# First-pass scores of the last batch: one 512-wide product and a VectorE maximum in place of two 256-wide products, a ScalarE step and a fused VectorE step

## The chip, the core and the metric

The kernel runs on one core of a Trainium2 chip. Its engines work side by side, each through its own list of instructions in order, and meet at semaphores: TensorE (PE in the profile, with PEld for the loading of a product's stationary operand), VectorE (DVE), ScalarE (ACT), GpSimd (POOL) and SyncE (SP), which here starts the transfers between HBM and the on-chip memory SBUF. Products are written to PSUM, which has eight banks of 512 float32 columns for each of 128 partitions. The metric is the device time of one execution in microseconds (us).

## What is computed

Two residual layers act on x of 8 batches x 512 tokens x 256 columns. The first is a cross-attention to 64 context rows with a top-32 selection per row. The second is a transformer block: layer norm, self-attention over the 512 tokens of a batch with 16 heads of 16 columns, and then a mixture of 8 experts of which each token uses one. The change is in the self-attention:

```python
hn = _layernorm(x, ln1_g, ln1_b)
q = (hn @ wq + bq).reshape(b, s, NH, D).transpose(0, 2, 1, 3)
k = (hn @ wk + bk).reshape(b, s, NH, D).transpose(0, 2, 1, 3)
v = (hn @ wv + bv).reshape(b, s, NH, D).transpose(0, 2, 1, 3)
scores = jnp.einsum('bhqd,bhkd->bhqk', q, k) / jnp.sqrt(jnp.float32(D))
attn = jax.nn.softmax(scores, axis=-1)
o = jnp.einsum('bhqk,bhkd->bhqd', attn, v)
```

A softmax needs the largest score of each row before its exponentials. The kernel computes the scores twice: a first pass for the maxima alone, and a second one, turned around, whose products already contain minus the maximum.

## The kernel before, in words

**Stages.** Each of the 8 batches goes through an x part (the cross-attention) and a self-attention part; the x part of batch b+1 runs beside the self-attention of batch b. After all batches a second program block sorts the tokens by expert and runs the experts. The last batch (b = 7) has no x part of a next batch beside its self-attention.

**Tiles of the self-attention.** The 16 heads form 4 groups g of 4 heads. For each group, `first_pass` makes 16 tiles n (4 blocks t of 128 queries x 4 heads h), each 128 queries x 512 keys in one PSUM bank. `max_turn` turns the group's maxima (`nmax`), `max_out` on ScalarE copies them with a minus sign to `cT`, and SyncE moves them into one row of the stacked queries `qs` (`max_load`). `second_pass` makes 16 tiles of 128 keys x 512 queries with that row included, `exps` on ScalarE takes their exponentials into `pt`, and `heads_out` on PE multiplies them with the values into the bank `ob`, four heads side by side (rows `ob<-pt,v` of the profile, one group of products for each t).

**How a maximum is made.** The keys are stacked in `ks`. Besides them, `kd` holds differences: upper key minus lower key, for 256 pairs of keys (made by the "d" products of `projections`, stored to and loaded from HBM). A first-pass tile is two products: lower 256 keys from `ks` (line 786) and differences from `kd` (line 787). ScalarE's `upper_keys` (line 1023) writes the relu of the difference half to one of three SBUF buffers `over`; VectorE's `maxima` (line 1244) adds it to the lower half and takes the maximum of the 256 sums in one fused instruction followed by a short read of its accumulator. Lower + relu(upper - lower) is the larger of both keys. Its last semaphore frees the bank.

**Banks.** Four banks `fr0` to `fr3` serve all tiles of the self-attention in rotation: each product takes the next bank in the order of a table (`FR_TURN`), and PE waits until whoever reads that bank's previous tile has released it (`fr_slot`). First-pass tiles are released by VectorE, second-pass tiles by ScalarE's exponential.

**What sets the order.** A table of planned times (`AT`, `due`) places every step; `weave` merges the steps of one engine by these numbers. So each engine's order is fixed when the program is built, the same in every run, and a late step delays all that stands behind it on its engine. In the last batch, first-pass tiles of groups 0 and 1 stand among the last steps of batch 6 (its output projections `fo`, `wo`, the residual rows `z`, their statistics and the gate's logits on VectorE).

**Lines.** 613 is the helper through which PE's products are recorded, 814 `heads_out`, 1013 `exps`, 1023 `upper_keys`, 1244 `maxima`, 1255 and 1263 the reciprocal and the normalisation of a group's output (`rz`, `on`), 1273, 1279, 1285 and 1293 the z rows, their statistics and the logits.

Of the kernel before, what the change touches and what calls it, by code (L numbers as in the profile page):

```python
# [9 lines left out]
ALU = mybir.AluOpType  # L10
ACT = mybir.ActivationFunctionType
AX = mybir.AxisListType

P = 128
B, S, DM = 8, 512, 256
# [12 lines left out]
G = NH // 4  # L28
# [142 lines left out]
def due(b, kind, n=0):  # L171
    first, shift, stretch = PLACE[kind in X_PART][0], *PLACE[kind in X_PART][1][b]
    return b * PERIOD + first + shift + stretch * (AT[kind][n] - first)
# [62 lines left out]
def program(nc, x, ctxT, maskb, wqT, wk, wv, wo, cols, fwq, fwk, fwv, fwo, bo, gate_w, gate_b,  # L236
            w1b, w2t, b2, ident_in, dcon_in, out):
    ctx = ExitStack()
    with ctx:
# [6 lines left out]
        def sem(name):  # L246
            return ctx.enter_context(nc.semaphore(name))
# [31 lines left out]
        def sa(name, shape, dt=F32):  # L279
            return attn_space.enter_context(nc.sbuf_tensor(name, shape, dt))  # L280
# [41 lines left out]
        ks = sa("ks", [P, 8, S], F32R)  # L322
# [6 lines left out]
        nmax = sa("nmax", [P, 2, 4 * NT])  # L329
# [42 lines left out]
        xs_full, fr_full, o_full = sem("xs_full"), sem("fr_full"), sem("o_full")  # L372
# [50 lines left out]
        def fr_written(eng, b, kind, n):  # L423
            eng.wait_ge(fr_full, FR_TURN[b, kind, n] + 1)
# [5 lines left out]
        def fr_bank(b, kind, n):  # L430
            return fr[FR_TURN[b, kind, n] % NFR]

        def fr_signal(b, kind, n):
            return fr_emptied[FR_TURN[b, kind, n] % NFR]
# [4 lines left out]
        def before(b, t, back, per=NT):  # L439
            n = b * per + t - back  # L440
            return (n // per, n % per) if n >= 0 else None
# [169 lines left out]
        def _(pe):  # L611
            def mm(o, l, r, first=True, last=True):
                return pe.matmul(o, l, r, start=first, stop=last)  # L613
# [48 lines left out]
            def fr_slot(b, kind, n):  # L662
                turn = FR_TURN[b, kind, n]
                if turn < NFR:
                    pe.wait_ge(kv_copied[1], HP)
                wait(pe, fr_emptied[turn % NFR], turn // NFR)
                return fr[turn % NFR]
# [108 lines left out]
            def first_pass(b, g):  # L776
                for n in range(16):
                    t, h = n // 4, n % 4
                    yield due(b, "fs", 16 * g + n)
                    slot = SLOT[g]  # L780
                    if n == 0:
                        pe.wait_ge(stack_loaded[slot], STACK * (b * SLOT.count(slot) + SLOT[:g + 1].count(slot)))
                        pe.wait_ge(keys_loaded[g % 2], KEYS * (2 * b + g // 2 + 1))
                    o = fr_slot(b, "fs", 16 * g + n)
                    left, key = qs[:, 4 * slot + h, t * P:(t + 1) * P], 4 * (g % 2) + h
                    mm(o[:, 0:S // 2], left, ks[:, key, 0:S // 2])
                    mm(o[:, S // 2:S], left, kd[:, key, :]).then_inc(fr_full, 1)

# [63 lines left out]
            def gate(b, t):  # L852
# [3 lines left out]
                for k in range(KT):  # L856
# [6 lines left out]
                     for part in (x_turn, x_scores, weights_turn, x_values, y_turn, out_turn, out_proj, z_turn, gate)]  # L863
                  + [part(b, g) for b in range(B) for g in range(G)
                     for part in (first_pass, max_turn, second_pass, heads_out, heads_turn)])


        @block.scalar
        def _(act):
# [186 lines left out]
            def z_turned(b, t):  # L1056
                yield due(b, "zo", t)
                fr_written(act, b, "zT", t)
                for k in range(KT):
# [5 lines left out]
                  + [part(b, t) for b in range(B) for t in range(NT)  # L1065
                     for part in (x_turned, scores_out, exponent, weights_turned, y_norm, y_norm2, y_turned, out_turned,
                                  z_norm, z_turned)]
                  + [part(b, g) for b in range(B) for g in range(G) for part in (exps, upper_keys, max_out, o_out)])


        @block.vector
        def _(dve):
            v = nc.vector
# [161 lines left out]
            def maxima(b, g):  # L1235
                for n in range(16):
                    t, h = n // 4, n % 4
                    yield due(b, "nx", 16 * g + n)
                    last = before(b, g, 2, G)
                    if n == 0 and last is not None:  # L1240
                        fr_written(dve, last[0], "ct", last[1])
                    dve.wait_ge(relu_ready, 16 * (G * b + g) + n + 1)
                    rest = over[:, (16 * g + n + 64 * b) % NREL, :]
                    v.tensor_tensor_reduce(rest, fr_bank(b, "fs", 16 * g + n)[:, 0:S // 2], rest, 1.0, -BIG, ALU.add, ALU.max,  # L1244
                                           nmax[:, g % 2, 4 * h + t:4 * h + t + 1])\
                     .then_inc(fr_signal(b, "fs", 16 * g + n), 1)
# [40 lines left out]
            def gate_logits(b, t):  # L1287
                yield due(b, "lg", t)
                fr_written(dve, b, "gt", t)
                if b == 0 and t == 0:  # L1290
# [8 lines left out]
                     for part in (upper, lower, head_max, merge, threshold, mask, sum_both, denominator,  # L1299
                                  denominator_inverse, residual, y_stats, y_moments, z_rows, z_stats, z_moments,  # L1300
                                  gate_logits)]
                  + [pick(b, t, r, q) for b in range(B) for t in range(NT) for r in range(3) for q in range(4)]
                  + [part(b, g) for b in range(B) for g in range(G) for part in (maxima, head_inverse, normalise)])


# [453 lines left out]
```

## Time and profile before

| | |
|---|---|
| time of the runs (median of 3; lowest) | 1403.99 us; 1402.66 us |
| span of the profiled execution, which is the time it shows | 1443.4 us |
| PE busy | 1296.1 us (90%) |
| VectorE busy | 942.6 us (65%) |
| ScalarE busy | 854.2 us (59%) |
| GpSimd busy | 682.9 us (47%) |
| `upper_keys` relu, 128x256, 512 of them | 178.7 us |
| `maxima`, fused, 128x256, 512 of them | 198.0 us |

A busy time counts an engine's instructions over the whole span, and the span consists of stages with different limits. A row of the profile gives line, engine, operation, the tile written and the tiles read, how many instructions, and their time; behind it stands how long the engine sat idle before them and which engine released it. The granted clock is that of PE, 1.00 for 2.4 GHz and 0.50 for 1.2 GHz; a mean in between is a mix of the two. Of the 512 first-pass tiles the last batch has 64, which start on PE between 958.3 and 1018.2 us of the span. The second program block starts at about 1056 us.

### The profile page before, as it was taken

What the parts mean: (1) busy time and instruction counts of PE and PEld (TensorE: products, weight loads), DVE (VectorE), ACT (ScalarE), POOL (GpSimd) and SP (SyncE); (2) the same over time, 40 slices, a digit from 0 to 9 for tenths busy, and PEclk for the clock granted to TensorE, in tenths of its full rate; (3) what the DMA queues carried; (4) which work ended last, traced back from release to release, by engine and by line L of the source; (5) the groups of instructions that cost most, each with busy time, mean ns of one, the idle gap of its engine ahead of it and who ended that gap; (6) DMA issues with size and microseconds to landing.
All of it is one profiled execution on the core that took longest, in us unless ns stands there. A gap on an engine that the chain in (4) does not pass through costs nothing. (4 is left out here: it accounts for less than half of the span.)

```text
span 1443.4 us, 27529 instructions
## 1 busy us (share of the span) xinstructions
PE 1296.1 (90%) x7138; PEld 922.7 (64%) x7138; DVE 942.6 (65%) x6185; ACT 854.2 (59%) x2061; POOL 682.9 (47%) x816
## 2 busy tenths in 40 slices
PE   7868799999999999999999999989828888888886
PEld 6445665666667567576566666655417778877775
DVE  4878979987997996997998899444162222222221
ACT  2335588788697787878878879778611222222221
POOL 3566373553555456346356355320133556655553
PEclk9989999999999999999999999999857999999998
DMA  5210651641842663374274174185132552554451
GB/s 183 86 54 37 155 97 41 166 90 37 180 97 63 129 133 78 85 158 83 73 157 93 35 179 92 42 202 90 44 108 85 179 172 66 195 194 154 154 178 23
DMA packets 104988, 161.15 MB, mean 112 GB/s; under 512 B 35058, under 2 KB 58232, under 8 KB 100760
## 3 DMA queue, kind: packets, MB, share of 16 engines
q1 hardware_dynamic: 86760, 106.51, 31.6%
q0 software_dynamic: 18096, 53.19, 11.6%
q8 instruction: 45, 0.74, 0.2%
q14 instruction: 87, 0.71, 0.2%
HBM read 161.81 MB, written 46.53 MB: 144 GB/s over the span
## 5 line engine op out<-in xcount | busy, mean ns | idle before, releaser
L1013 ACT ACTIVATE pt<-fr 128x512 f32<-128x512 f32 x512 | 277.0, 617 | 25.7 <-PE fr L613 22.5
L1244 DVE CUSTOM_DVE_ANT_0 over<-fr,over 128x256 f32<-128x256 f32 x512 | 198.0, 419 | 85.8 <-ACT over L1023 79.2
L1023 ACT ACTIVATE over<-fr 128x256 f32<-128x256 f32 x512 | 178.7, 391 | 52.9 <-PE fr L613 48.5
L613 PE MATMUL fr<-qs,ks 128*128 128x512 f32 x512 | 189.1, 452 | 3.7 <-DMA qs<-cT 1.3
L613 PE MATMUL fr<-ks,qs 128*128 128x256 f32 x512 | 170.0, 350 | 7.7 <-DVE nmax L1244 3.7
L1358 POOL TENSOR_TENSOR m<-m,e 128x1024 f32<-128x1024 f32 x32 | 75.9, 2370 | 184.9 <-DVE m L1180 184.9
L613 PEld LDWEIGHTS fr<-qs,ks 128*128 128x128 f32 x512 | 87.1, 188 | 86.5 <-issue 50.5
L613 PE MATMUL fr<-kd,qs 128*128 128x256 f32 x512 | 137.0, 282 | 0.0
L814 PE MATMUL ob<-pt,v 128*32 128x512 f32 x1024 | 136.4, 605 | 0.6 <-ACT pt L1013 0.5
L613 PEld LDWEIGHTS fr<-ks,qs 128*128 128x128 f32 x512 | 97.1, 190 | 43.6 <-DVE nmax L1244 25.0
L613 PE MATMUL xs<-VW,pT 128*128 128x256 f32 x512 | 120.0, 389 | 1.8 <-issue 1.7
L613 PE MATMUL xs<-M,xnT 128*128 128x512 f32 x256 | 120.3, 592 | 0.2 <-ACT xnT L872 0.2
L1645 ACT ACTIVATE znT<-fr,col 128x128 f32<-128x128 f32 x78 | 31.5, 453 | 138.7 <-remote 76.9
L613 PEld LDWEIGHTS xs<-VW,pT 128*128 128x128 f32 x512 | 98.7, 196 | 16.2 <-issue 2.3
L613 PEld LDWEIGHTS fr<-kd,qs 128*128 128x128 f32 x512 | 97.9, 191 | 8.0 <-issue 4.8
L1627 PE MATMUL xs<-w2s,mid 128*128 128x256 f32 x320 | 76.8, 385 | 24.7 <-DVE mid L1577 23.9
L1157 DVE MAX8 lo<-lo 128x8 f32<-128x32 f32 x512 | 93.1, 183 | 0.0
L1158 DVE MAX8 nh<-nhi 128x8 f32<-128x32 f32 x512 | 92.4, 182 | 0.0
L1151 DVE MAX8 lo<-lo 128x8 f32<-128x32 f32 x512 | 92.4, 181 | 0.0
L1152 DVE MAX8 nh<-nhi 128x8 f32<-128x32 f32 x512 | 92.0, 181 | 0.0
L1155 DVE MATCH_REPLACE8 nhi<-nh,nhi 128x32 f32<-128x32 f32 x512 | 92.0, 180 | 0.0
L1154 DVE MATCH_REPLACE8 lo<-lo 128x32 f32<-128x32 f32 x512 | 91.8, 179 | 0.0
(211 smaller groups left out, 2943.7 us busy)
## 6 DMA issues: line engine op xcount, KB each, us to landing
parts_d<-parts SPq DMA_DIRECT2D x32, 512.0 KB, 4.2
ks<-parts_d SPq DMA_DIRECT2D x128, 128.0 KB, 3.9
qs<-parts_d SPq DMA_DIRECT2D x128, 128.0 KB, 4.1
xy_d<-xy SPq DMA_DIRECT2D x32, 256.0 KB, 4.0
kd<-diff_d SPq DMA_DIRECT2D x128, 64.0 KB, 4.0
xyf<-xy_d SPq DMA_DIRECT2D x32, 256.0 KB, 4.2
rows_d<-row SPq DMA_DIRECT2D x32, 256.0 KB, 3.4
diff_d<-diff SPq DMA_DIRECT2D x16, 256.0 KB, 2.3
```

The source lines that it names most:

```text
L613: return pe.matmul(o, l, r, start=first, stop=last)
L814: ins = pe.matmul(ob[VC * h:VC * h + VC, :], v32[:, t, 4 * g + h, :], pt[:, t % 2, h, :], start=(t == 0), stop=(t == NT - 1))
L1013: act.activation(pt[:, t % 2, h, :], fr_bank(b, "st", 16 * g + n)[:, :], ACT.Exp, scale=D ** -0.5)\
L1023: act.activation(over[:, (16 * g + n + 64 * b) % NREL, :], fr_bank(b, "fs", 16 * g + n)[:, S // 2:S], ACT.Relu)\
L1151: v.max(lo17[:, h, 1:9], lv[:, h, :])
L1152: ins = v.max(nh17[:, h, 0:8], nv[:, h, :])
L1154: v.match_replace(lv[:, h, :], lo17[:, h, 1:9], lv[:, h, :], -BIG)
L1155: ins = v.match_replace(nv[:, h, :], nh17[:, h, 0:8], nv[:, h, :], -BIG)
L1157: v.max(lo17[:, h, 9:17], lv[:, h, :])
L1158: ins = v.max(nh17[:, h, 8:16], nv[:, h, :])
L1244: v.tensor_tensor_reduce(rest, fr_bank(b, "fs", 16 * g + n)[:, 0:S // 2], rest, 1.0, -BIG, ALU.add, ALU.max, nmax[:, g % 2, 4 * h + t:4 * ...
L1627: ins = pe.matmul(EO[q][:, 0:DM], mid[:, q, f, :], w2s[:, q, f, :], start=(f == 0), stop=(f == FT - 1))
```

## The change

In the last batch alone, a first-pass tile is one product of 512 columns with all keys of `ks`; ScalarE's `upper_keys` is not issued; VectorE waits for the product itself and takes the maximum over the 512 columns out of the bank with a plain reduction. Batches 0 to 6 stay as they are. The difference products, their stores and the loads of `kd` remain in all batches, the last too, and so do the bank order and the places of all other steps. The changed kernel has 64 products and 64 weight loads fewer on PE, 64 activations fewer on ScalarE, and on VectorE 64 reductions for 64 fused instructions with their 64 accumulator reads. The waits for `over` buffers go with them.

```diff
@@ first_pass (PE)
                     left, key = qs[:, 4 * slot + h, t * P:(t + 1) * P], 4 * (g % 2) + h
+                    if b == B - 1:
+                        mm(o[:, :], left, ks[:, key, :]).then_inc(fr_full, 1)
+                        continue
                     mm(o[:, 0:S // 2], left, ks[:, key, 0:S // 2])
                     mm(o[:, S // 2:S], left, kd[:, key, :]).then_inc(fr_full, 1)
@@ ScalarE's steps
-                  + [part(b, g) for b in range(B) for g in range(G) for part in (exps, upper_keys, max_out, o_out)])
+                  + [part(b, g) for b in range(B) for g in range(G) for part in (exps, max_out, o_out)]
+                  + [upper_keys(b, g) for b in range(B - 1) for g in range(G)])
@@ maxima (VectorE)
+                    if b == B - 1:
+                        fr_written(dve, b, "fs", 16 * g + n)
+                        v.tensor_reduce(nmax[:, g % 2, 4 * h + t:4 * h + t + 1], fr_bank(b, "fs", 16 * g + n)[:, :],
+                                        AX.X, ALU.max).then_inc(fr_signal(b, "fs", 16 * g + n), 1)
+                        continue
                     dve.wait_ge(relu_ready, 16 * (G * b + g) + n + 1)
```

The order of instructions is shown at one place, the long run of first-pass tiles that ends group 2 and begins group 3. On PE before, around the turn of group 1's output (`ident,osb`), each bank takes two products of 256 columns:

```order
L613 MATMUL fr3<-ks,qs 128x256
L613 MATMUL fr3<-kd,qs 128x256
L613 MATMUL fr0<-ks,qs 128x256
L613 MATMUL fr0<-kd,qs 128x256
L613 MATMUL fr1<-ks,qs 128x256
L613 MATMUL fr1<-kd,qs 128x256
L613 MATMUL fr2<-ks,qs 128x256
L613 MATMUL fr2<-kd,qs 128x256
L616 MATMUL fr3<-ident,osb 128x128 x4
L613 MATMUL fr0<-ks,qs 128x256
L613 MATMUL fr0<-kd,qs 128x256
L616 MATMUL fr1<-ident,nmax 16x128
```

On PE now, at the same place:

```order
L613 MATMUL fr3<-ks,qs 128x512
L613 MATMUL fr0<-ks,qs 128x512
L613 MATMUL fr1<-ks,qs 128x512
L613 MATMUL fr2<-ks,qs 128x512
L616 MATMUL fr3<-ident,osb 128x128 x4
L613 MATMUL fr0<-ks,qs 128x512
L616 MATMUL fr1<-ident,nmax 16x128
```

The banks and the steps between are the same; each pair has become one product. On VectorE before, at the end of group 2's tiles and the start of group 3's (`rz` and `on` belong to group 1's output):

```order
L1244 ISA over,nmax<-fr1,over 128x256
L1244 ISA nmax 128x1
L1244 ISA over,nmax<-fr2,over 128x256
L1244 ISA nmax 128x1
L1255 RECIPROCAL rz<-fr3 128x16
L1263 TENSOR_TENSOR on<-fr3,rz 128x4x64
L1244 ISA over,nmax<-fr0,over 128x256
L1244 ISA nmax 128x1
L1244 ISA over,nmax<-fr2,over 128x256
L1244 ISA nmax 128x1
```

On VectorE now, at the same place:

```order
L1248 TENSOR_REDUCE nmax<-fr1 128x1
L1248 TENSOR_REDUCE nmax<-fr2 128x1
L1264 RECIPROCAL rz<-fr3 128x16
L1272 TENSOR_TENSOR on<-fr3,rz 128x4x64
L1248 TENSOR_REDUCE nmax<-fr0 128x1
L1248 TENSOR_REDUCE nmax<-fr2 128x1
```

Nothing has changed places; two instructions per tile have become one that reads the whole bank. On ScalarE before, at the end of group 1's exponentials (`pt`), the relus stand between and behind them:

```order
L1013 ACTIVATE pt<-fr3 128x512
L1013 ACTIVATE pt<-fr0 128x512
L1023 ACTIVATE over<-fr1 128x256
L1013 ACTIVATE pt<-fr2 128x512
L1023 ACTIVATE over<-fr3 128x256
L1013 ACTIVATE pt<-fr0 128x512
L1023 ACTIVATE over<-fr1 128x256
L1023 ACTIVATE over<-fr2 128x256
L1023 ACTIVATE over<-fr3 128x256
```

On ScalarE now, from the same exponentials to the first of group 2:

```order
L1016 ACTIVATE pt<-fr3 128x512
L1016 ACTIVATE pt<-fr0 128x512
L1016 ACTIVATE pt<-fr2 128x512
L1016 ACTIVATE pt<-fr0 128x512
L875 ACTIVATE osb<-ob 128x512
L875 ACTIVATE cT<-fr1 16x128
L1016 ACTIVATE pt<-fr1 128x512
```

Between the last exponential of group 1 and the first of group 2, ScalarE has only the copies of `osb` and `cT` left.

## Rows read from the trace of the kernel before

**Rows 1.** Busy time by stretch: us, busy time and count per engine, clock, DMA.
```profile
958.20:980.20 22.00, 19.29 (x114) 15.14 (x112) 15.61 (x79) 18.52 (x54) 6.31 (x15) 1.00 0.64 157
980.20:992.40 12.20, 11.99 (x65) 4.77 (x66) 0.00 (x0) 11.76 (x25) 0.00 (x0) 1.00 0.62 93
...
1000.00:1007.50 7.50, 6.78 (x49) 4.84 (x45) 5.67 (x31) 5.61 (x17) 0.00 (x0) 1.00 0.46 78
```

**Rows 2.** Waits, 958 to 1020.4 us; the last row 992.4 to 1000.1 alone.
```profile
DVE over L1244 <- ACT over L1023: 17.9, 21, 5.6
...
PEld fr L613 <- DVE nmax L1244: 6.4, 15, 0.8
...
PEld fr L616 <- DVE nmax L1244: 2.0, 3, 1.2
...
PEld fr L613 <- DVE nmax L1244: 1.2, 3, 0.6
```

**Rows 3.** VectorE and ScalarE by line and shape, 958 to 980.5: busy, mean | idle.
```profile
L1244 DVE CUSTOM_DVE_ANT_0 over<-fr,over 128x256 f32<-128x256 f32 x32 | 12.2, 422 | 5.1 <-ACT over L1023 4.5 <-PE fr L613 0.5
...
L1273 DVE TENSOR_TENSOR z<-fr,xyf 128x256 f32<-128x256 f32 x3 | 1.3, 425 | 2.2 <-PE fr L613 1.9 <-issue 0.3
L1279 DVE BATCH_NORM_STATS2 zstat<-z 128x6 f32<-128x256 f32 x3 | 1.3, 424 | 0.0
L1285 DVE BATCH_NORM_AGGREGATE zmv<-zstat 128x2 f32<-128x6 f32 x4 | 0.7, 178 | 0.0
L1293 DVE TENSOR_TENSOR logits<-fr,gb_b 128x8 f32<-128x8 f32 x4 | 0.6, 160 | 0.0
L1229 DVE TENSOR_TENSOR diff<-fr,diff 128x256 fp32r<-128x256 f32 x1 | 0.4, 394 | 0.0
...
L1023 ACT ACTIVATE over<-fr 128x256 f32<-128x256 f32 x32 | 11.1, 384 | 1.6 <-PE fr L613 1.2
```

**Rows 4.** Timeline of VectorE in the first batch: start, us, instruction.
```profile
116.84 0.68 DVE L1135 TENSOR_REDUCE mx<-nhi 128x16 f32<-128x512 f32 x1
117.44 0.19 DVE L1151 MAX8 lo<-lo 128x8 f32<-128x32 f32 x1
```

**Rows 5.** Timeline of VectorE in the run of first-pass tiles.
```profile
1003.53 0.42 DVE L1244 CUSTOM_DVE_ANT_0 over<-fr,over 128x256 f32<-128x256 f32 x1
...
1004.57 0.25 DVE L1255 RECIPROCAL rz<-fr 128x16 f32<-128x16 f32 x1
...
1005.20 0.42 DVE L1244 CUSTOM_DVE_ANT_0 over<-fr,over 128x256 f32<-128x256 f32 x1
```

**Rows 6.** VectorE by line and shape, whole run: 512 columns read from PSUM.
```profile
L1231 DVE SCALAR_TENSOR_TENSOR parts<-fr,col,parts 128x512 fp32r<-128x512 f32 x32 | 23.3, 732 | 7.4 <-ACT parts L873 7.4
```

**Rows 7.** Timeline of PE: the first product of stretch D.
```profile
1000.00 0.39 PE L613 MATMUL fr<-ks,qs 128*128 128x256 f32 x1
```

**Rows 8.** Timeline of VectorE: ends of the runs of maxima in the last batch.
```profile
958.35 0.43 DVE L1273 TENSOR_TENSOR z<-fr,xyf 128x256 f32<-128x256 f32 x1 [1.18 <-PE fr L613]
...
980.05 0.08 DVE L1244 DVE_READ_ACCUMULATOR2_ANT nmax<- 128x1 f32 x1
...
1000.96 0.42 DVE L1244 CUSTOM_DVE_ANT_0 over<-fr,over 128x256 f32<-128x256 f32 x1 [0.80 <-ACT over L1023]
...
1008.43 0.08 DVE L1244 DVE_READ_ACCUMULATOR2_ANT nmax<- 128x1 f32 x1
...
1010.16 0.09 DVE L1244 DVE_READ_ACCUMULATOR2_ANT nmax<- 128x1 f32 x1
...
1018.48 0.42 DVE L1244 CUSTOM_DVE_ANT_0 over<-fr,over 128x256 f32<-128x256 f32 x1 [1.84 <-ACT over L1023]
...
1019.86 0.08 DVE L1244 DVE_READ_ACCUMULATOR2_ANT nmax<- 128x1 f32 x1
```

**Rows 9.** Timeline of ScalarE: the second pass of group 2.
```profile
1009.64 5.92 ACT L1013 ACTIVATE pt<-fr 128x512 f32<-128x512 f32 x11
```

**Rows 10.** Busy time by stretch, one batch earlier; the clock stands third from the end.
```profile
755.00:760.00 5.00, 4.88 (x26) 4.46 (x26) 3.97 (x28) 4.22 (x13) 1.25 (x3) 0.66 0.09 30
```

## Prediction, written before the changed kernel was run

> **What bounds the kernel now.** I read the page first: TensorE (PE) is busy for most of the span, VectorE and ScalarE for less, but these are averages over stages with different limits, and the change touches one stage only: the self-attention of the last batch. There the VectorE line of the 40 slices thins out, since no further batch feeds it, while ScalarE stays high. So the next view is the table of busy time by stretch [rows 1]. I cut the stage by what PE's order holds. Stretch A, 958.2 to 980.2 us, has first-pass tiles of head groups 0 and 1 among the end of batch 6. B, 980.2 to 992.4, has only second passes. C, 992.4 to 1000.0, mixes seven second-pass tiles with first-pass tiles of group 2. D, 1000.0 to 1007.5, is a run of 16 first-pass tiles (groups 2 and 3). Then come E, a short mix, F, second pass alone, and G, the last six first-pass tiles, up to 1020. The reader is to see that ScalarE is nearly full in A and B (18.52 us of 22.00, 11.76 of 12.20) and less so in D (5.61 of 7.50), and that VectorE does 15.61 us in A and nothing in B.
>
> Third, the waits of the stage [rows 2]: VectorE waits 17.9 us for ScalarE's relu, but PE's weight loads wait for the maxima only 6.4 + 2.0 us. The first number looks like the prize; the second is nearer to what it is worth, since PE has four banks in rotation and runs ahead.
>
> **The change part by part.** Per tile, 64 tiles in all:
>
> PE issues one product of 512 columns in place of two of 256. The columns stay the same and the clock is full here, so I count no gain for PE; the first half is busy for 0.39 us [rows 7], which I also take for the whole until its bank can be read. The loads of kd and the difference products stay as they are, and so do all DMAs.
>
> ScalarE loses 64 relus of about 0.38 us [rows 3], 25 us, if it were the only limit.
>
> VectorE's fused add and maximum over 256 columns (422 ns [rows 3]) becomes a maximum over 512. What a busy engine pays is the distance of starts: three of the old ones span 1003.53 to 1004.57, 0.35 us each [rows 5], so a row's last 0.08 us overlaps the next. The trace has the same operation at the same length, reading SBUF: the reduction of 128x512 takes 0.68 us and the next instruction starts 0.60 us after it [rows 4]. So 0.60 us in place of 0.35, and a result after 0.68 us in place of relu (0.38), handoff and 0.50 (0.42 + 0.08).
>
> A PSUM source is the unknown. From below it costs nothing: z, 256 columns from PSUM, takes 425 ns and the statistics of the same width from SBUF 424 [rows 3]. From above, the 512-wide operation that reads PSUM takes 732 ns [rows 6], 0.05 us more; it has two more operands, so I take the lower, 0.60, and keep 0.65 for the range. The Trainium skill (VectorE: DVE Perf Modes, "The TRN2 errata") prices a PSUM source at 62 cycles over an SBUF source, which would make 0.065 us per tile and put the sum below at +5.9 us; the pair of 256-wide rows does not show it.
>
> **A.** VectorE's other work here is 3 z, 3 statistics, 4 aggregates, 4 logits and one difference [rows 3]. Less 0.08 us each for the overlap this is 3 x 0.345 + 3 x 0.344 + 4 x 0.10 + 4 x 0.08 + 0.31 = 3.1 us. With 32 x 0.60 = 19.2 it is 22.3 us, from z at 958.35 [rows 8]: without any idle the last maximum would end at 980.73, against 980.13 now, so +0.6. VectorE's waits for PE in A (0.5, and 2.2 less the 1.2 that lie ahead of that z) would make +2.1 if all stayed. I take the middle, +1.4. Most of it arises at the end of A, where nine reductions follow each other while PE needs their banks. The order of all engines is fixed, so PE enters B 1.4 us later. B has no work that changes and ScalarE full, so it hides nothing.
>
> **C, D and E.** In C PE waited three times for a maximum, 1.2 us in all [rows 2]. A bank's turn shortens there by about 0.38 + 0.50 - 0.68 = 0.2 us for each, more where the relu also stood behind an exponential; I take 0.7 us (bounds 0 and 1.2). D then starts at 999.3, and its first tile is ready 0.5 us later (0.39 and a handoff), 999.8 instead of 1000.96 [rows 7, 8]. Now the run: 16 x 0.60 + 0.63 for the reciprocal and the normalisation in its middle (1004.57 to 1005.20 [rows 5]) + 0.08 = 10.3 us, to 1010.1; before it ended at 1008.51 [rows 8], so +1.6. Two tiles of E follow at 0.60, to 1011.3 against 1010.25: +1.0, because E's old tiles were held up by exponentials on ScalarE. The sixth second-pass product of group 2 waits for that bank, and the exponentials of F run back to back from 1009.64 for 5.92 us [rows 9], so F passes the +1.0 on.
>
> **G.** The last four tiles took 1018.48 to 1019.94 [rows 8]. Now they need 4 x 0.60 + 0.08 = 2.5 us instead of 1.46, and start earlier by the relu and part of the exponential ahead of it, 0.4 to 1.0 us: +0.3 (0 to +0.6). What is late next is the turn of the maxima, its load to qs, the last 16 exponentials and all behind, and they are not touched.
>
> Sum: 1.4 + 1.0 + 0.3 = **+2.7 us**. Bounds of the waits: 0.6 + 0.5 + 0 = +1.1 and 2.1 + 1.7 + 0.6 = +4.4. About 50 tiles (32, 18, 3) lie in runs that VectorE limits, so each 0.01 us in the spacing moves the sum by 0.5 us; with 0.65 it is +5.2.
>
> The profiled span is 1443.4 us, 39.4 above the median 1403.99 us of the runs. The page does not say where those lie; I carry the difference over unchanged: 1446.1 us of span, 1406.7 us of time.
>
> **The rivals.**
> - *Slower, VectorE drains between reductions.* If each starts only when the last has ended, the spacing is 0.68 (or 0.73 by [rows 6]): 50 x 0.08 = +4.0, or 50 x 0.13 = +6.5, on top: 1410.7 to 1413.2 us. Against it stand the 0.60 of [rows 4]; for it, that no reduction here follows another reduction out of PSUM. It would exceed 2% (28 us) only at a spacing of 1.1 us, which no row comes near. The Trainium skill (VectorE: DVE Perf Modes, "The DRAIN you can't avoid") states that the next operation waits until the pipe is empty, and names instructions that are not held as an exception; by the rule alone it would be 1410.7 us, and the rows of both widths here overlap by 0.08 us.
> - *Faster, the relay is what counts.* If a reduction held VectorE for under 0.546 us, A and D would end no later than now and the shorter turn of a bank would be left over. At the old 0.35 all of PE's 8.4 us of waits [rows 2] would go at most: 1395.6 us, more likely 1398 to 1402. For it speaks that PE does wait for the maxima; against it that twice the columns have never come for under 0.60.
> - *The clock falls.* In the same kind of stretch one batch earlier, first-pass tiles with gaps of 0.2 to 0.4 us on PE, the granted clock averages 0.66 over 755 to 760 us [rows 10], that is 3.4 us at half of 2.4 GHz. With the reductions PE's gaps in A's end and in D grow to about 0.35 us per tile. While VectorE is the limit a slower PE is hidden; where it reaches into B or F, each such spell takes up to 1.7 us. Two spells: 1410.1 us.
> - *The change does nothing here,* because a load or ScalarE's exponentials hold the next stretch anyway: 1403 to 1405 us. Against it: no load is named among the waits of A to E.
>
> **How the numbers follow.** Forecast 0.50 (1405 to 1409); drains 0.14; relay 0.14; clock 0.14; nothing 0.08. The range 1400.5 to 1412.5 leaves out the better part of the relay case and the dear end of the drain case, about 0.16. A measurement of this kernel can tell some 2% from no change: the stage is 62 us of the run, 28 us is more than the 25 us of relu that leave, and a loss of 28 needs 1.1 us per tile. So faster by over 2% 0.01, within 2% 0.97, slower by over 2% 0.02.
>
> **What would show it.** In the new profile: the 128x512 reduction from fr at 0.68 to 0.73 us, with starts 0.60 to 0.65 apart in the nine of A and the sixteen of D; D's run ending some 10 us after its start instead of 7.5; B and F as long as before; ScalarE's busy time down by about 25 us and the last maximum 1 to 4 us later. Wrong if the starts are 0.35 or 0.9 apart, if the span from the last maximum on changes by more than a microsecond or two (the clock's spells may lie differently there), or if a load becomes what group 2 or 3 waits for.

## The result and the profile after

Ten executions of each kernel on one chip: 1409.35 us with the change (median), 1403.78 us before; ratio 1.0039, 95% interval 1.0022 to 1.0055, that is 3.1 to 7.7 us slower. One execution of each kernel, 6746.71 us before and 1862.11 us after, lies far from the rest and is not in the ratio. The forecast was 1406.7 us, +2.7. Sign and range (1400.5 to 1412.5) hold; the measured difference, 5.6 us, is about double the forecast. By 2% the kernel is the same; what follows is about the 5 us.

The profiled executions span 1443.4 us before and 1410.1 us after, which says nothing of the change: a second profile of before (run e5 below) spans 1395.1 us, and the 48 us between the two profiles of before lie almost all in the second program block, behind the attention. So I compare stretches of the last batch, counted from one row that stands ahead of every changed instruction of VectorE: the third-last z of batch 6 ([rows 8], 958.35 us; after the change 962.96 us). The 4.6 us between the two are no price of the new code: they are there at the first reciprocal of batch 0 (197.2 us before, 202.1 after), up to which the granted clock is 0.94 and 0.92, and run e9 below, as quick as before, has its row at 962.48 us too.

The page after, busy time and relu's line:

```profile
PE 1296.3 (92%) x7074; PEld 922.5 (65%) x7074; DVE 958.3 (68%) x6121; ACT 835.2 (59%) x1997; POOL 682.1 (48%) x816
...
L1026 ACT ACTIVATE over<-fr 128x256 f32<-128x256 f32 x448 | 156.7, 391 | 50.0 <-PE fr L613 46.2
```

ScalarE's relus fall from 512 to 448. Its busy time falls by 19.0 us (854.2 before), VectorE's grows by 15.7 (942.6 before). The change did what its words say: ScalarE got lighter and the kernel longer.

The new maximum (L1248), all 64: duration min/median/max in ns, what it waited for, and who waited for it (us, times):

```profile
L1248 DVE TENSOR_REDUCE nmax<-fr x64: 656/680/693, 963.5 to 1031.1; 128x1 f32<-128x512 f32 x64
...
  PE fr L613: 9.6, 8
...
  PEld fr L613: 9.9, 26
  PEld fr L616: 2.8, 3
```

PE's weight loads now wait 9.9 + 2.8 us for maxima, against 6.4 + 2.0 [rows 2], and 26 times instead of 15. Timeline of VectorE in stretch A after the change (start, us, instruction, idle before it):

```profile
962.96 0.42 DVE L1282 TENSOR_TENSOR z<-fr,xyf 128x256 f32<-128x256 f32 x1 [1.18 <-PE fr L613]
...
967.81 0.42 DVE L1282 TENSOR_TENSOR z<-fr,xyf 128x256 f32<-128x256 f32 x1 [1.13 <-PE fr L613]
...
972.22 0.42 DVE L1282 TENSOR_TENSOR z<-fr,xyf 128x256 f32<-128x256 f32 x1 [1.07 <-PE fr L613]
...
975.83 2.49 DVE L1248 TENSOR_REDUCE nmax<-fr 128x1 f32<-128x512 f32 x4 [0.20 <-PE fr L613]
...
978.64 7.86 DVE L1248 TENSOR_REDUCE nmax<-fr 128x1 f32<-128x512 f32 x13 [0.24 <-PE fr L613]
986.82 0.69 DVE L1248 TENSOR_REDUCE nmax<-fr 128x1 f32<-128x512 f32 x1 [0.32 <-PE fr L613]
...
987.61 1.29 DVE L1248 TENSOR_REDUCE nmax<-fr 128x1 f32<-128x512 f32 x2
```

Thirteen reductions follow each other in 7.86 us: (7.86 - 0.68) / 12 = 0.60 us from start to start. The stretch, 962.96 to 988.90 us, is 25.9 us long; by [rows 8] it was 21.8. The same view for the rest of the stage:

```profile
1001.58 0.26 DVE L1264 RECIPROCAL rz<-fr 128x16 f32<-128x16 f32 x1 [12.69 <-PE fr L616]
...
1005.14 3.48 DVE L1248 TENSOR_REDUCE nmax<-fr 128x1 f32<-128x512 f32 x5 [1.06 <-PE fr L613]
1009.05 4.87 DVE L1248 TENSOR_REDUCE nmax<-fr 128x1 f32<-128x512 f32 x8 [0.42 <-PE fr L613]
1013.84 0.24 DVE L1264 RECIPROCAL rz<-fr 128x16 f32<-128x16 f32 x1
...
1014.46 5.46 DVE L1248 TENSOR_REDUCE nmax<-fr 128x1 f32<-128x512 f32 x9
1020.19 0.69 DVE L1248 TENSOR_REDUCE nmax<-fr 128x1 f32<-128x512 f32 x1 [0.27 <-PE fr L613]
1026.61 1.29 DVE L1248 TENSOR_REDUCE nmax<-fr 128x1 f32<-128x512 f32 x2 [5.73 <-PE fr L613]
1029.29 2.49 DVE L1248 TENSOR_REDUCE nmax<-fr 128x1 f32<-128x512 f32 x4 [1.39 <-PE fr L613]
```

The sixteen tiles of D run from 1009.05 to 1014.46 + 7 x 0.60 + 0.68 = 1019.3 us, 10.3 us (7.55 before, [rows 8]).

Busy time by stretch, once more the second profile of before, then after. The rows, with bounds rounded to 0.1 or 0.2 us, are A, B (to the first reciprocal of the last batch), C to E (to the 58th maximum), F with G (to the last maximum), and a stretch that the prediction left out, here H: from the last maximum to the reciprocal of group 3. The clock is third from the end of a row (1.00 is 2.4 GHz, 0.5 would be 1.2 throughout).

```profile
958.60:980.00 21.40, 19.33 (x113) 15.04 (x111) 15.44 (x79) 18.12 (x54) 6.30 (x15) 1.00 0.57 138
980.00:992.60 12.60, 12.40 (x68) 5.13 (x69) 0.04 (x1) 12.10 (x25) 0.00 (x0) 1.00 0.64 95
992.60:1010.20 17.60, 16.07 (x94) 9.70 (x92) 11.32 (x56) 14.50 (x40) 0.00 (x0) 1.00 0.42 71
1010.20:1019.90 9.70, 9.38 (x56) 4.17 (x56) 2.24 (x12) 8.65 (x20) 0.00 (x0) 1.00 0.00 0
1019.90:1033.70 13.80, 10.97 (x57) 4.23 (x56) 0.71 (x3) 9.24 (x19) 0.00 (x0) 1.00 0.18 58
```

```profile
962.90:988.90 26.00, 22.48 (x82) 13.68 (x79) 22.92 (x47) 8.81 (x22) 6.28 (x15) 0.87 0.68 150
988.90:1001.60 12.70, 12.58 (x68) 5.11 (x68) 0.02 (x1) 12.26 (x26) 0.00 (x0) 1.00 0.48 78
1001.60:1020.90 19.30, 17.36 (x67) 7.54 (x65) 17.33 (x30) 6.32 (x13) 0.00 (x0) 0.96 0.36 61
1020.90:1031.80 10.90, 10.25 (x51) 3.94 (x49) 3.77 (x6) 7.64 (x15) 0.00 (x0) 0.91 0.00 0
1031.80:1047.60 15.80, 11.70 (x57) 4.77 (x57) 0.68 (x2) 9.09 (x19) 0.00 (x0) 0.89 0.16 52
```

In A and in C to E ScalarE's and VectorE's columns have changed places: 18.1 of 21.4 us and 15.4 before, 8.8 and 22.9 of 26.0 after. And three things were not in the forecast: two waits of 1.1 us ahead of z's, a clock below 1.00 in four of the five rows, and H longer by 2 us though nothing in it changed.

### The profile page after: what moved, and what is told of

Its sections match the earlier page's. It is cut to its first block and busy times, and to the rows that moved or that the text cites. A ratio compares the mean times of both kernels' runs of the same rounds, so it can differ in the third digit from the quotient of the medians.

```text
span 1410.1 us, 27209 instructions
## 1 busy us (share of the span) xinstructions
PE 1296.3 (92%) x7074; PEld 922.5 (65%) x7074; DVE 958.3 (68%) x6121; ACT 835.2 (59%) x1997; POOL 682.1 (48%) x816
## 5 line engine op out<-in xcount | busy, mean ns | idle before, releaser
L1253 DVE CUSTOM_DVE_ANT_0 over<-fr,over 128x256 f32<-128x256 f32 x448 | 173.4, 418 | 68.3 <-ACT over L1026 61.7
L1026 ACT ACTIVATE over<-fr 128x256 f32<-128x256 f32 x448 | 156.7, 391 | 50.0 <-PE fr L613 46.2
L613 PE MATMUL fr<-ks,qs 128*128 128x256 f32 (+1 forms) x512 | 177.7, 372 | 8.9 <-DVE nmax L1253 3.3
L613 PE MATMUL fr<-kd,qs 128*128 128x256 f32 x448 | 120.3, 283 | 0.0
L613 PEld LDWEIGHTS fr<-kd,qs 128*128 128x128 f32 x448 | 86.3, 193 | 7.8 <-issue 4.8
L1359 POOL TENSOR_TENSOR e<-s,mx 128x1024 f32<-128x1024 f32 x32 | 60.9, 1903 | 62.7 <-issue 36.9
L1161 DVE MAX8 lo<-lo 128x8 f32<-128x32 f32 x512 | 90.2, 176 | 0.0
L1155 DVE MAX8 lo<-lo 128x8 f32<-128x32 f32 x512 | 90.2, 176 | 0.0
L1156 DVE MAX8 nh<-nhi 128x8 f32<-128x32 f32 x512 | 89.7, 175 | 0.0
L1162 DVE MAX8 nh<-nhi 128x8 f32<-128x32 f32 x512 | 89.5, 175 | 0.0
L1159 DVE MATCH_REPLACE8 nhi<-nh,nhi 128x32 f32<-128x32 f32 x512 | 89.1, 174 | 0.0
L1381 POOL TENSOR_TENSOR m<-m,rden 128x1024 f32<-128x1024 f32 x32 | 60.9, 1903 | 47.8 <-DVE rden L1205 47.8
```

Source lines behind the costliest of these rows:

```text
L1026: act.activation(over[:, (16 * g + n + 64 * b) % NREL, :], fr_bank(b, "fs", 16 * g + n)[:, S // 2:S], ACT.Relu)\
L1155: v.max(lo17[:, h, 1:9], lv[:, h, :])
L1156: ins = v.max(nh17[:, h, 0:8], nv[:, h, :])
L1159: ins = v.match_replace(nv[:, h, :], nh17[:, h, 0:8], nv[:, h, :], -BIG)
L1161: v.max(lo17[:, h, 9:17], lv[:, h, :])
L1162: ins = v.max(nh17[:, h, 8:16], nv[:, h, :])
```

## The experiments

Three theories stood against each other. V: VectorE's 0.60 us per maximum sets the loss. L: the loads of xyf that landed late do. K: the granted clock does. All runs are in one table, with lengths in us of the stretches just named, read from VectorE's timeline of each run's profile, A from the start of the third-last z, "last z" how long after that the last z of batch 6 starts, "stage" A to G together. Half clock is the length of a stretch times twice what its clock lacks to 1.00. The ratio is to before on the same chip, 95% interval behind it.

| run | last z | A | B | C to E | F, G | stage | H | half clock in A / H | ratio |
|---|---|---|---|---|---|---|---|---|---|
| before | 7.8 | 21.8 | 12.6 | 17.5 | 9.7 | 61.6 | 13.9 | 0 / 0 | |
| e5 before again | 7.0 | 21.3 | 12.6 | 17.5 | 9.7 | 61.1 | 13.9 | 0 / 0 | 0.9994 (0.9978 to 1.0011) |
| after | 9.3 | 25.9 | 12.7 | 19.3 | 10.9 | 68.8 | 15.8 | 6.8 / 3.4 | 1.0039 (1.0022 to 1.0055) |
| e1 after again | 9.0 | 25.6 | 12.7 | 19.0 | 10.2 | 67.5 | 16.7 | 6.8 / 6.8 | 1.0033 (1.0013 to 1.0052) |
| e2 groups 0, 1 | 7.5 | 23.6 | 12.7 | 17.9 | 9.7 | 63.8 | 14.5 | 3.4 / 3.4 | 1.0033 (1.0015 to 1.0052) |
| e3 groups 2, 3 | 7.1 | 21.3 | 12.6 | 19.0 | 10.2 | 63.1 | 14.5 | 0 / 3.4 | 1.0033 (1.0015 to 1.0052) |
| e4 half maximum | 8.3 | 19.6 | 13.1 | 15.3 | 9.7 | 57.6 | 14.6 | 0 / 0 | 0.9994 (0.9975 to 1.0014) |
| e6 every second | 7.2 | 22.7 | 12.7 | 19.1 | 10.3 | 64.8 | 14.2 | 0 / 3.4 | 1.0044 (1.0029 to 1.0059) |
| e7 without kd | 6.9 | 24.4 | 12.7 | 19.0 | 10.2 | 66.3 | 15.1 | 3.4 / 3.4 | 1.0033 (1.0014 to 1.0051) |
| e8 doubled | 8.1 | 24.9 | 12.7 | 20.8 | 10.5 | 69.0 | 14.0 | 0 / 0 | 1.0048 (1.0030 to 1.0065) |
| e9 seven tiles | 7.6 | 22.0 | 12.6 | 17.2 | 9.7 | 61.5 | 13.9 | 3.4 / 0 | 0.9993 (0.9975 to 1.0011) |
| e10 relu kept | 8.8 | 26.2 | 12.3 | 20.7 | 10.7 | 69.9 | 15.1 | 0 / 3.4 | 1.0064 (1.0045 to 1.0083) |
| e11 filler | 7.8 | 23.8 | 12.7 | 19.0 | 10.2 | 65.7 | 13.9 | 3.4 / 0 | 1.0020 (1.0005 to 1.0035) |

A time resolves some 0.2% here, 2 to 3 us; C to E repeats within 0.3 us where the code of groups 2 and 3 is the same. So most readings go by stretches. They are those of one execution each: in e1 stage and H are 9 us longer than before, but the profiled execution, 1412.64 us, is the longest of its twelve, whose median is 1405.93.

**e1, the changed kernel again.** No edit.

> The changed kernel once more, for a second profile. In the first one the stage, counted from the third-last z of batch 6 (start 962.96 us) to the last maximum (end 1031.78), was 68.8 us long, against 61.6 before, and 4.2 of the 7.2 us more arose up to the last maximum of group 1. Theory V (VectorE's own 0.60 us per maximum sets the loss): the same stretches again within 0.5 us, so 25.9 us up to the last maximum of group 1 and 68.8 in all; 1.003 to 1.006 of the time before. Theory L (the two waits of 1.1 us for z's in that stretch are for loads of xyf that landed 7.6 us after their issue in the first profile, against 6.2 before, by chance): 24 to 25 us there, other z waits. Theory K (the granted clock, at half for 6.8 + 3.4 us inside the stage, sets it): the length follows the time at half clock of this execution.

The loss is there again: 1.0033. C to E agrees within 0.3 us. F and G are 10.2 us at full clock, 10.9 with a clock of 0.91 in the first profile: that spell cost 0.7 us there and 0.3 at the end of E. The last z is late again (9.0), so theory L is neither confirmed nor dropped by this run.

**e2 and e3, the change in two halves.**

```diff
-                    if b == B - 1:
+                    if b == B - 1 and 16 * g + n in NEW:
                         mm(o[:, :], left, ks[:, key, :]).then_inc(fr_full, 1)
                         continue
```

NEW is 0 to 31 in e2, 32 to 63 in e3; ScalarE's relus and VectorE's fused maxima of the other tiles stay.

> The change for head groups 0 and 1 of the last batch alone (32 tiles); groups 2 and 3 keep relu and the fused maximum. Theory V: the profile's +4.2 us of this stretch, nothing behind it: 1408.0 us, ratio 1.003. By the forecast's own step A: +1.4 us, ratio 1.001. Theory L: between the two, and different from execution to execution. If ScalarE's relief were worth something: at or under 1.000.

> The change for head groups 2 and 3 alone; groups 0 and 1 as before. Forecast's steps C to G: +1.3 us, ratio 1.001. By the profile of the changed kernel: +1.8 up to the end of E and +1.2 in F and G, so +3.0 us, ratio 1.002. Theory K: the +1.2 in F and G is there only if the clock falls in this stretch. The sum of this run and the one on groups 0 and 1 should give the +5.5 us measured for the whole change, if the parts add up.

Against a mean stage of 61.4 us in the two profiles of before, e2 is 2.5 us longer, 2.0 of it in A, and e3 1.7 us, 1.5 in C to E and 0.5 in F and G. In e2 the last z came 7.5 us after the third-last, as it did before, and A cost 2 us instead of over 4. The two times are each 1.0033, as much as the whole, but their intervals (2.1 to 7.3 us) hold what the stages with H show, 3.1 and 2.3 us; the times can't say how the loss is shared, the stretches can.

**e4, the maximum over half the columns.** The upper half of the keys is left out of it.

```diff
-  v.tensor_reduce(nmax[:, g % 2, 4 * h + t:4 * h + t + 1], fr_bank(b, "fs", 16 * g + n)[:, :],
+  v.tensor_reduce(nmax[:, g % 2, 4 * h + t:4 * h + t + 1], fr_bank(b, "fs", 16 * g + n)[:, 0:S // 2],
                   AX.X, ALU.max).then_inc(fr_signal(b, "fs", 16 * g + n), 1)
```

> The change with the maximum taken over the first 256 of the 512 columns: the upper half of the keys is left out of the maximum (so the exponent's shift is not the row's maximum). One product of 512 columns on PE, no relu on ScalarE, and VectorE at about 0.33 us per tile (a 256-wide operation of 0.42 us less the overlap of 0.08), which is no more than before. Theory V: the loss goes and the shorter relay is left over: 1396 to 1402 us, ratio 0.995 to 0.999. Theory K or L (the loss has nothing to do with VectorE's 0.60 us): still 1.002 to 1.004.

Its maximum, all 64, and a run of thirteen of them on VectorE's timeline:

```profile
L1253 DVE TENSOR_REDUCE nmax<-fr x64: 392/416/426, 959.1 to 1015.7; 128x1 f32<-128x256 f32 x64
```

```profile
971.27 4.43 DVE L1253 TENSOR_REDUCE nmax<-fr 128x1 f32<-128x256 f32 x13 [0.24 <-PE fr L615]
```

(4.43 - 0.42) / 12 = 0.33 us from start to start. With everything else as in the changed kernel, A is 19.6 and C to E 15.3 us: the stage is 3.8 us shorter than before. So the shorter relay is worth something, and the loss of the change hangs on the 0.60 us. Theory L alone falls here: the last z comes 8.3 us behind the third-last, and yet the loss is gone. Theory K alone is not tested by it, since PE's clock is full throughout the stage; it falls with C to E, which is 1.5 us longer at full clock in e1, e3, e7 and e11. As an estimate, a straight line between this run (0.33 us, 57.6) and e11 (0.60 us, 65.7) meets before's 61.4 at 0.33 + 0.27 x 3.8 / 8.1 = 0.46 us. The time, 0.9994, is above theory V's range and no gain that can be told from none; the stage with H, 3.1 us shorter, would be 0.9978, which the interval holds.

**e5, before against before.** No edit.

> The kernel before, unchanged, timed against itself: what a difference of nothing looks like, and a second profile of before. Ratio 1.000, its interval about 0.002 to either side; if the ratio comes out 0.3% away from 1, the 0.3 to 0.4% of the change cannot be told from the choice of executions. Stage from the third-last z of batch 6 to the last maximum: 61.7 us in the first profile of before (21.9 up to the last maximum of group 1, then 12.5, 17.6 and 9.7). Theory L: the two z's behind the first follow it by 7.0 to 9.3 us also here, by the loads of that execution. Theory K: no spell at half clock inside the stage.

0.9994, 0.9978 to 1.0011: the ratios of 1.0033 and more are not the choice of executions.

**e6, every second tile.** NEW is 1, 3, 5 to 63.

> The change for every second tile of the last batch (32 of 64, in all four groups): VectorE pays 0.60 and 0.35 us in turn, 0.475 in the mean, ScalarE relu of half the tiles. From the run with half the columns (0.334 us per maximum, stage 57.6 us) and the changed kernel (0.60 us, 67.5 us, of which 1.2 us late loads) a straight line gives break-even with before (61.7 us) at about 0.45 us: theory V says a stage of 61.5 to 63.5 us, ratio 1.000 to 1.001. If the relay alone counted, every tile without relu would gain: under 61 us and under 1.000.

64.8 us, longer than the straight line allows. A (22.7 us) lies half way between before and e2 or e11, and so does D's run (8.7 us, against 7.55 before and 10.3 with all tiles changed): half the tiles cost half the loss. C to E is as long as with all tiles changed, but 0.8 us of it is a delay of group 2's first product on PE, against the reciprocal that opens C, that no other profile has. The profile names no one that PE waits for:

```profile
998.66 0.36 PE L615 MATMUL fr<-ks,qs 128*128 128x256 f32 x1 [0.57 <-issue]
```

Whether the mixture brings this delay is not shown, nor why the time, 1.0044, lost as much as with all tiles. The line of e4 runs through kernels with one kind of tile, and a mixture does not lie on it.

**e7, without the loads of kd that nothing reads any more.**

```diff
-  for r, part in enumerate((0, 1, 0, 1)):
+  for r, part in enumerate((0, 1, 0, 1) if b < B - 1 else ()):
       sp.dma_start(kd[D * r:D * r + D, 4 * (g % 2):4 * (g % 2) + 4, :].bitcast(F32), diff_rows(part))\
```

> The changed kernel without the 16 loads of kd in the last batch (64 KB each), which nothing reads any more. Four of them go out 5 us ahead of the third-last z of batch 6, when all 16 DMA engines are busy. Theory L: the loads of xyf that the last two z's wait for land earlier, the last of these z's comes 7 to 8 us behind the third-last (9.3 and 9.0 in the two profiles of the changed kernel), and the stretch up to the last maximum of group 1 is 23 to 24.5 us instead of 25.6 to 25.9; about 1 us in the time, ratio to before 1.002 to 1.003. If these loads have nothing to do with it: 25.6 us or whatever the execution draws, ratio 1.003 to 1.004.

After the change the last two z's wait for PE by the profile, but PE's product for the last z had ended by 970.7 and this z starts at 972.22; what ended with the wait is the load of xyf. Loads of xyf and of kd around the third-last z (times of issue and time to landing, us), after the change:

```profile
L590 SPq DMA_DIRECT2D xyf<-xy_d x2: 338/354/370, 962.2 to 964.5; - x2
...
DMA to landing us min/median/max: 5.5/6.6/7.6
```

```profile
L559 SPq DMA_DIRECT2D kd<-diff_d x4: 425/426/426, 957.8 to 959.2; - x4
...
DMA to landing us min/median/max: 6.2/6.4/6.6
```

In e7, and kd in e5:

```profile
L592 SPq DMA_DIRECT2D xyf<-xy_d x2: 338/354/370, 963.0 to 965.3; - x2
...
DMA to landing us min/median/max: 3.3/4.2/5.2
```

```profile
L559 SPq DMA_DIRECT2D kd<-diff_d x4: 425/426/426, 953.5 to 954.9; - x4
...
DMA to landing us min/median/max: 3.3/3.6/3.9
```

After the change the second load was issued at 964.5 and landed 7.6 us later, at 972.1; the z starts at 972.22. Without the kd loads it landed after 5.2 us, and the last z came 6.9 us behind the third-last, somewhat sooner than theory L had it (7 to 8). That A's 24.4 us lie in that theory's range (23 to 24.5) is luck: at A's end PE is at half clock, and VectorE waits there for 1.30 and 0.46 us where it waits for 0.32 in e11. Busy time by stretch and VectorE's wait in e7:

```profile
983.20:988.20 5.00, 4.89 (x15) 3.72 (x15) 3.22 (x6) 2.07 (x5) 0.00 (x0) 0.66 0.27 41
```

```profile
985.61 0.69 DVE L1254 TENSOR_REDUCE nmax<-fr 128x1 f32<-128x512 f32 x1 [1.30 <-PE fr L615]
```

From the last z on, A takes 17.5 us here and 16.0 in e2 and e11. The time shows no gain, 1.0033.

The last z is 8.1 to 9.3 us late in five of the six runs in which all 64 tiles have the new product and kd is loaded, and 6.9 to 7.8 in the others. But the slow loads are there before the first changed product: the four kd loads before the four shown landed over 3 us ahead of it in every profile, and took 5.5 to 5.8 us (median) in just those five runs, 3.8 to 5.1 in the other seven that have them. So the delay was under way before the new code ran; why these executions drew it stays open.

**e8, each product twice.**

```diff
+  mm(o[:, :], left, ks[:, key, :])
   mm(o[:, :], left, ks[:, key, :]).then_inc(fr_full, 1)
```

> The changed kernel with each 512-column product of the last batch's first pass issued twice into the same bank (the same values). PE is busy for about 0.24 us more per tile where VectorE takes 0.60, so its gaps are filled without new work on another engine. Theory K: the granted clock stays at full in the stage (6.8 us at half in both profiles of the changed kernel), and the stage is up to 1 us per spell shorter, 66 to 67.5 us. Theory V: VectorE's 0.60 us holds the runs with or without a spell, so the stage does not get shorter; it is 0 to 3 us longer where a bank's turn is on the path (0.24 us later each), ratio to before 1.003 to 1.006.

Busy time by stretch, A and H of this run:

```profile
962.60:987.50 24.90, 24.37 (x113) 17.36 (x111) 22.91 (x47) 8.62 (x21) 6.30 (x15) 1.00 0.65 155
...
1031.60:1045.60 14.00, 11.08 (x57) 4.32 (x57) 0.74 (x3) 9.40 (x19) 0.00 (x0) 1.00 0.19 57
```

PE is busy for 24.4 of 24.9 us and its clock stays at 1.00. From the last z on, A takes 24.9 - 8.1 = 16.8 us, as long as with 6.8 us at half clock in after and e1 (16.7), but the two lose their time at different places. Against e2 and e11 (16.0), e8 is 0.5 us longer in A's last four tiles, where the doubled products delay a bank. After and e1 have lost 0.6 us by the 20th maximum, right behind the last z, where PE is at half clock and VectorE waits for it twice (0.20 and 0.24 us in the timeline above): the four products ahead of the second wait take 2.24 us on PE there and 1.56 in e2 and e11. So e8 does not show what the clock costs in A. Its spells in four profiles do. Busy time by stretch inside a spell, after the change, then in e2, then in e11:

```profile
975.20:978.70 3.50, 3.50 (x10) 2.70 (x11) 3.05 (x8) 1.10 (x3) 1.78 (x4) 0.50 0.00 0
```

```profile
975.60:978.90 3.30, 3.30 (x7) 1.56 (x7) 3.30 (x7) 0.27 (x1) 0.00 (x0) 0.50 0.00 0
```

```profile
980.50:983.80 3.30, 3.30 (x7) 1.59 (x6) 3.30 (x7) 0.00 (x0) 0.00 (x0) 0.50 0.42 132
```

In e2 and e11 VectorE, the third engine in the row, has no gap: the slower clock is hidden behind it. In after it is full for 3.05 of 3.50 us, and in e7, at A's end, for 3.22 of 5.00. So in A a spell cost nothing, 0.6 or 1.5 us, by where it fell. C to E is 1.8 us longer in e8 (each bank comes later), and H is back at 14.0 us.

**e9, the change for seven tiles alone.** NEW is 32 to 38, the tiles of C.

> The change for the seven tiles of group 2 alone that stand among the last second-pass tiles of group 1, where ScalarE has exponentials in between; the other 57 tiles keep relu and the fused maximum. From the traces so far: PE went through this stretch (first product of group 2 to the third batch of value products) in 6.22 us in the changed kernel against 6.57 before, and the stretches with runs of first-pass tiles lost. So if the loss sits in the runs, this version gains that 0.3 to 0.7 us in the stage: 60.5 to 61.3 us against 61.2 to 61.7, ratio 0.9995 to 1.000, not to be told from before by its time. If any maximum of 0.60 us costs: longer than 61.7.

C to E is 17.2 us instead of 17.5, the one stretch where the change gains with a maximum over all keys. The stage, 61.5 us, misses the expected 60.5 to 61.3 by what A, where nothing differs from before, took more here (22.0). The time, 0.9993, can't be told from before.

**e10, the relus kept.**

```diff
-  fr_written(dve, b, "fs", 16 * g + n)
+  dve.wait_ge(relu_ready, 16 * (G * b + g) + n + 1)
   v.tensor_reduce(nmax[:, g % 2, 4 * h + t:4 * h + t + 1], fr_bank(b, "fs", 16 * g + n)[:, :],
```

and ScalarE's part upper_keys runs for the last batch as before.

> The changed kernel with ScalarE's 64 relus kept as work that nobody uses, and VectorE's maximum over 512 columns waiting for each. It is the change's price without its relief. Theory V (VectorE's 0.60 us sets the runs, relief of ScalarE worth something only between exponentials): the runs end as in the changed kernel, the mixed stretches lose their gain; stage 68 to 71 us (67.5 and 68.8 with the relief), ratio 1.004 to 1.007. If the relief were worth as much as the run over half the columns says (that stage was 57.6 us against 61.4 before, 3.8 us): stage about 71 us, ratio 1.006 to 1.008.

69.9 us and 1.0064, inside both theories' ranges for the time, and in theory V's for the stage. D's run is 10.3 us, as theory V said. Against e1, e7 and e11, C to E is 1.7 us longer and F and G 0.5, and from the last z on A takes 17.4 us against 16.0 in e2 and e11. These sum to 3.5 us, close to the 3.8 of e4, so this run does not tell the two theories apart: the relief pays, and the wider reduction costs more.

**e11, PE kept busy in H.**

```diff
   o = fr_slot(b, "st", 16 * g + n)
+  if b == B - 1 and g == G - 1 and n == 0:
+      for _ in range(6):
+          mm(o[:, :], ks[:, 4 * (g % 2), 0:P], ks[:, 4 * (g % 2), :])
   if n == 0:
       pe.wait_ge(c_loaded, 16 * (G * b + g + 1))
```

> The changed kernel with six 512-column products without use on PE while it waits for the load of the last group's maxima (1.4 us of work in a wait of 2.8 us; 1.3 us in before). From the last maximum to the reciprocal of group 3 it took 15.8, 16.7 and 15.1 us in three versions with the whole change, each with 3.4 to 6.8 us at half clock in it, and 13.8 us in both profiles of before and 14.0 in the run with doubled products, all at full clock there. Theory K (the longer wait lets the clock fall, and the second pass behind it pays): full clock in this stretch, 13.9 to 14.9 us, 1 to 2 us less in the time: ratio 1.002 to 1.003. Otherwise: 15 to 17 us with a spell at half clock, ratio 1.003 to 1.005.

PE's timeline in H, after the change and with the filler:

```profile
1035.31 3.51 PE L613 MATMUL fr<-qs,ks 128*128 128x512 f32 x8 [2.73 <-DMA qs<-cT]
1038.75 1.61 PE L817 MATMUL ob<-pt,v 128*32 128x512 f32 x8
1040.29 1.19 PE L613 MATMUL fr<-qs,ks 128*128 128x512 f32 x4
1041.41 1.06 PE L817 MATMUL ob<-pt,v 128*32 128x512 f32 x8
```

```profile
1030.41 1.64 PE L613 MATMUL fr<-ks 128*128 128x512 f32 x6
1032.33 3.21 PE L613 MATMUL fr<-qs,ks 128*128 128x512 f32 x8 [0.27 <-DMA qs<-cT]
1035.47 1.07 PE L820 MATMUL ob<-pt,v 128*32 128x512 f32 x8
```

Eight value products take 1.61 us behind the wait of 2.73, and 1.06 two rows later or with the filler. H is 13.9 us at full clock, as before; in e7 and e10, with as quick a load of the maxima, it is 15.1 with 3.4 us at half. The ratio falls to 1.0020. Theory K holds for H.

## Why the prediction was right and wrong

**Price of a maximum: right.** 0.68 us (656 to 693 ns) with starts 0.60 apart, out of PSUM as out of SBUF [rows 4]. The drain rival falls: if each reduction waited for the end of the last, thirteen would take 13 x 0.68 = 8.8 us, and the row has 7.86. The Trainium skill (VectorE: DVE Perf Modes, "The DRAIN you can't avoid") states that the next operation does not start before the pipe is empty, and that one that is not held starts earlier; these rows go with the exception. The price of a PSUM source does not show in these rows. The Trainium skill (VectorE: DVE Perf Modes, "The TRN2 errata") puts it at 62 cycles more than an SBUF source, an estimate of 0.68 + 0.065 = 0.745 us; the trace has 0.68.

**A: wrong in size.** Forecast +1.4, bounds +0.6 to +2.1. In e2 and e11, where the z's came as in before, A is 23.6 and 23.8 us, 1.8 and 2.0 us longer than in the profile that the forecast started from. VectorE is busy for 22.7 us where the sum had 22.4, and idle for 0.8 and 1.1 us where "I take the middle" gave 0.75: both a little low, inside the bounds. What failed is that the sum had no term for what came on top. In the two profiles of the changed kernel A is another 1.9 to 2.2 us longer than in e2 and e11. Of this, 1.3 to 1.6 us is the last z's delay (9.0 and 9.3 us against 7.5 and 7.8) by xyf loads that landed late, and 0.6 us is the spell at half clock behind that z. "No load is named among the waits" was true of the rows, but the z's wait, put down there to PE and to "issue" [rows 3], was ended by its load in that profile too (issued at 957.6 and 959.9, landed 4.8 and 6.2 us later; the z's start at 962.52 and 966.15).

**B, D and F: as told.** B is 12.7 us against 12.6; D's run is 10.3 us, to the digit; F passes on what it gets.

**C: right in kind, half the size.** Forecast a saving of 0.7 us. PE went from the first product of group 2 to the third batch of group 1's value products in 6.2 us instead of 6.6, and e9 gains 0.3. D's first maximum starts 0.8 us sooner (e1, e7, e11) where 1.2 was forecast, and E gave back 0.4 us of D's longer run where 0.6 was forecast. So C to E is 1.5 us longer, against a forecast of +1.0.

**G: +0.5 at full clock** (e1, e3, e7, e11), forecast +0.3, bounds 0 to 0.6.

With 2.1 for A, from both profiles of before, these terms sum to 2.1 + 0.1 + 1.5 + 0.5 = 4.2 us; e2 and e3 add up to 2.5 + 1.7, and e11 shows 65.7 - 61.4 = 4.3 with a time of +2.8 (0.7 to 4.9). The forecast's upper bound was +4.4. The measured +5.6 us lie above it; that they lie in the range is owed to the room it left for the rivals.

**The tail "not touched": wrong.** The prediction allowed the clock a microsecond or two there, but not in its sum. H grew by 1.2 to 2.8 us in the four runs with the new maximum on all tiles and nothing to fill PE's gaps (after, e1, e7, e10), and by 0.1 us or less in e8 and e11. In after and e1 1.0 us of it is the maxima's load, below. The 14.6 us of e4 are at full clock: there the last maximum comes ahead of a copy to `osb` that still stands before `cT` on ScalarE, and `cT` ends 1.3 us behind the last maximum instead of 0.6.

**The clock rival** was right that a spell costs where it reaches past the runs that VectorE limits: 1.5 us at A's end in e7 (up to 1.7 was its price), 0.6 us in A and 0.3 + 0.7 us in E, F and G of after. It did not name H, where the clock costs 1.2 us in e7 and e10; spells of 3.4 us at half clock stand in H of e2, e3 and e6 too, for 0.3 to 0.6 us. No profile has a spell in D's run. What sets a spell's place to the microsecond was not tried.

**The relay rival** was right that a shorter relay is worth time (e4: 3.8 us) and wrong on the point from which: 0.546 us was forecast, about 0.46 by the line through e4 and e11. By the same estimate the 50 tiles that were to carry the spacing into the sum are about 8.1 / 0.27 = 30.

**ScalarE's relief** came to 19.0 us of busy time where 25 was forecast; by relu's line it is 178.7 - 156.7 = 22.0, and the other 3 us are time that the relus shared with other steps of ScalarE.

## What to carry to other kernels

When work moves from one engine to another, ask which of the two is full in each stretch and not over the whole run: ScalarE was relieved of 19 us and the kernel took 5 us longer, because in the runs of first-pass tiles VectorE's 0.60 us per tile took the place of a pace of 0.43 (D before: (7.55 - 0.63) / 16) that two engines and PE had shared. A wait that the profile puts down to an engine long done was a load here, and needs a term of its own in the sum. A stretch where nothing changes can still pay for what comes ahead of it, through the clock: a few products without use in PE's wait took H from 15.1 us back to 13.9. And whether a slower clock costs anything depends on the place: in A the same 3.4 us at half were free where VectorE was full and cost 1.5 us where it was not.

## What the runs showed of the hardware that was not expected

The same loads of kd, issued at the same place and landed before any code that differs had run, took 3.4 to 4.1 us in one execution (e5) and 5.3 to 5.9 in another (after).

The 8-KB load of the last maxima into qs took 1.8 us from issue to landing in all profiles but two. In those two (after and e1) it took 2.8 and 2.9, and SP's next issue took long as well. SP in H, after the change and in e5:

```profile
1032.44 0.51 SPq L580 DMA_DIRECT2D qs<-cT  x1
1033.04 1.34 SPq L590 DMA_DIRECT2D xyf<-xy_d  x1
```

```profile
1020.42 0.51 SPq L580 DMA_DIRECT2D qs<-cT  x1
1021.02 0.53 SPq L590 DMA_DIRECT2D xyf<-xy_d  x1
```

In the same 7 us of those two a packet of the page's "q8 instruction" queue (0.02 MB) was moved, and of none of the eleven others. That it was the cause was not tried.
